# SiLU straight from PSUM, units of the mixture at odd steps, routing spread over steps 11 to 21

## The edit

SiLU reads each of a unit's two g tiles in PSUM and writes `g_act`; the copy is gone, and so is the semaphore `g_ready`. Both g tiles are made on the unit's first step, SiLU runs on the second, and h stays on the fourth and fifth. Units begin at steps 5, 9 and 15 of a segment's 16, so that they are 4, 6 and 6 steps apart (5 or 6 before). In routing the search for the best two is cut into one step each, the making of the slots is parted from the reading of the rank tile, and the parts lie on steps 11 to 21 (10 to 14 before). Scatters lie on steps 20 to 30 (16 to 30 before), gathers on 41 to 51 (41 to 56 before).

```diff
--- before.py
+++ after.py
@@ -46,20 +46,21 @@
 PLAIN = tuple(n for n in range(N) if n not in TURNED)
 
 
-FINISH = {2: ("turn", 0), 3: ("turn", 1), 5: ("out", 0)}
+FINISH = {2: ("turn", 0), 3: ("turn", 1), 6: ("out", 0)}
 PREPARE = {0: ("u", 1), 3: ("z", 0), 4: ("z", 1), 8: ("xdbl", 0), 10: ("dt", 0), 11: ("dt", 1)}
 GATE, SESSION, ROWS_OUT, SOFT, SUM, SKIP, ODD = 1, 6, 10, 12, 13, 13, 14
 B_TURN, DTU_TURN = 9, 15
 EARLY_U = 14
 NEXT_TURN = {29: 0, 30: 1, 45: 2, 46: 3}
-ROUTE = {12: ("best", 0), 13: ("comb", 0)}
-ROUTE_TILES = {10: [("x1T", 0), ("x1T", 1)], 11: [("logits", 0)], 13: [("rank", 0)]}
-WEIGH = {46: 0, 50: 1, 54: 2, 58: 3}
-MIX = {51: 0, 58: 1}
+ROUTE = {15: ("best", 0), 16: ("best", 1), 19: ("slots", 0), 21: ("comb", 0)}
+RATIO = 18
+ROUTE_TILES = {11: [("x1T", 0), ("x1T", 1)], 13: [("logits", 0)], 17: [("rank", 0)]}
+WEIGH = {46: 0, 50: 1, 52: 2, 58: 3}
+MIX = {51: 0, 59: 1}
 NORMS = {
-    6: [("stats", -1, 1)], 7: [("spread", -1, "mid")], 8: [("root", -1, "mid"), ("newton", -1, "mid")], 9: [("apply", -1, 1)],
-    59: [("stats", 2, 0), ("stats", -2, 2)], 60: [("spread", 0, "ends")], 61: [("root", 0, "ends")],
-    62: [("newton", 0, "ends")], 63: [("apply", -2, 2)], 2: [("apply", 1, 0)],
+    7: [("stats", -1, 1)], 8: [("spread", -1, "mid")], 9: [("root", -1, "mid"), ("newton", -1, "mid")], 10: [("apply", -1, 1)],
+    60: [("stats", 2, 0), ("stats", -2, 2)], 61: [("spread", 0, "ends")], 62: [("root", 0, "ends"), ("newton", 0, "ends")],
+    63: [("apply", -2, 2)], 2: [("apply", 1, 0)],
 }
 
 
@@ -72,11 +73,11 @@
     return table
 
 
-SCATTER = spread_out(16, 17, 18, 18, 20, 20, 22, 22, 24, 24, 26, 26, 28, 28, 30, 30)
-GATHER = spread_out(41, 42, 42, 44, 44, 46, 46, 48, 50, 50, 52, 52, 54, 54, 56, 56)
-SP_EVENTS = {1: ("store", -3), 12: ("res_load", 0), 52: ("xn_load", 2)}
-UNIT_STARTS = (36, 41, 47, 52, 57, 63, 68, 73, 79, 84, 89, 95)
-AROUND = (32,) + UNIT_STARTS + (100,)
+SCATTER = spread_out(20, 20, 21, 22, 22, 23, 24, 24, 25, 26, 26, 27, 28, 28, 29, 30)
+GATHER = spread_out(41, 42, 42, 43, 44, 44, 45, 46, 46, 47, 48, 48, 49, 50, 50, 51)
+SP_EVENTS = {1: ("store", -3), 13: ("res_load", 0), 52: ("xn_load", 2)}
+UNIT_STARTS = (37, 41, 47, 53, 57, 63, 69, 73, 79, 85, 89, 95)
+AROUND = (33,) + UNIT_STARTS + (101,)
 
 
 def start_of(u):
@@ -96,13 +97,13 @@
 for u in range(-1, UNITS + 1):
     ffn_at(start_of(u) + 2, "fold", u, 0)
 for u in range(UNITS):
-    ffn_at(start_of(u) + 2, "silu", u)
-    ffn_at(start_of(u + 1) + 4, "y_store", u)
+    ffn_at(start_of(u) + 1, "silu", u)
+    ffn_at(start_of(u + 1) + 3, "y_store", u)
     for j in range(2):
         if 2 * u + j < TILES:
             ffn_at(start_of(u - 2) + 3 + j if u > 1 else start_of(-1) - 1 + 2 * u + j, "xs_load", 2 * u + j)
             ffn_at(start_of(u - 1) - 1 + j, "tile_load", 2 * u + j)
-            ffn_at(start_of(u) + j, "g", 2 * u + j, 0)
+            ffn_at(start_of(u), "g", 2 * u + j, 0)
             ffn_at(start_of(u) + 3 + j, "h", 2 * u + j, 0)
 
 SCRATCH_TILES = ("u", "z", "xdbl", "dt", "turn", "out", "xnT", "x1T", "logits", "rank", "fold", "g", "h", "bT", "dT", "drv", "mix")
@@ -156,7 +157,7 @@
     following = ((seg + 1) // NSEG, (seg + 1) % NSEG)
     back = 0 if k else 1
     left = [(t, t[1] - back, back) for t in tiles_at((k - 1) % STEPS) if t[0] != "drv"]
-    evacs = [("evac", off, t, back) for t, off, back in left if t[0] not in BY_VECTOR]
+    evacs = [("evac", off, t, back) for t, off, back in left if t[0] not in BY_VECTOR and t[0] != "g"]
     takes = [("take", off, t, back) for t, off, back in left if t[0] in BY_VECTOR]
     decays = [("decay0", *at(k + 2))] + evacs
     if (k + 1) % N in PLAIN:
@@ -164,8 +165,8 @@
     events = [("row_load", *at(k + 3))]
     if local == N - 1:
         events.append(("uc0", *following))
-    if ROUTE.get(k - 1, ("",))[0] == "best":
-        decays.insert(1, ("ratio", -1))
+    if k == RATIO:
+        decays.append(("ratio", -1))
     decays[1:1] = [e for e in NORMS.get(k, []) if e[0] == "root"]
     if (k + 2) % N in TURNED:
         decays[1:1] = [("decay1", *at(k + 2)), ("turned_drive", *at(k + 2))]
@@ -460,7 +461,6 @@
         xs_loaded = [sem(f"xs_loaded_{i}") for i in range(RING)]
         w_loaded = [sem(f"w_loaded_{i}") for i in range(W_RING + ROWS)]
         y_stored = [sem(f"y_stored_{i}") for i in range(2)]
-        g_ready = sem("g_ready")
         raw_loaded, raw_ready, raw_copied, cut_ready, rest_cut, half_ready, low_cut, bias_stored, zeroed = (
             sem(n) for n in ("raw_loaded", "raw_ready", "raw_copied", "cut_ready", "rest_cut", "half_ready", "low_cut", "bias_stored", "zeroed"))
         consts_ready = sem("consts_ready")
@@ -904,10 +904,13 @@
 
             def silu(q, u):
 
-                n = len(tiles_in(u))
                 for i in tiles_in(u):
-                    bank_wait(act, TILE_AT["g", q, i])
-                act.activation(g_act[:, 0:n], g_act[:, 0:n], ACT.Silu).then_inc(g_ready, 1)
+                    nth, prior = TILE_AT["g", q, i], tile_before(q, i)
+                    if ("h", *prior) in TILE_AT:
+                        bank_wait(act, TILE_AT["h", *prior])
+                    act.wait_ge(scratch_ready, nth + 1)
+                    ins = act.activation(g_act[:, i % 2, :], scratch[:, nth % BANKS, :], ACT.Silu)
+                    ins.then_inc(scratch_free[nth % BANKS], 1)
 
             def z_silu(b, off, s):
 
@@ -988,11 +991,6 @@
                 elif name == "logits":
                     act.activation(logits[:], bank[:, 0:BLK * E].rearrange("p (i e) -> p i e", i=BLK),
                                    ACT.Copy).then_inc(left, 1)
-                elif name == "g":
-                    before = tile_before(q, s)
-                    if ("h", *before) in TILE_AT:
-                        bank_wait(act, TILE_AT["h", *before])
-                    act.activation(g_act[:, s % 2, :], bank, ACT.Copy).then_inc(left, 1)
                 elif name == "fold":
                     if s > 0:
                         n = len(tiles_in(s - 1))
@@ -1298,7 +1296,7 @@
 
             def hidden(nth, q, i):
 
-                dve.wait_ge(g_ready, q * UNITS + i // 2 + 1)
+                bank_wait(dve, TILE_AT["g", q, i])
                 before = tile_before(q, i)
                 if ("h", *before) in TILE_AT:
                     dve.wait_ge(scratch_ready, TILE_AT["fold", before[0], before[1] // 2 + 1] + 1)
@@ -1345,11 +1343,14 @@
                 dve.scalar_tensor_tensor(place[:], begins[:].rearrange("p (o e) -> p o e", o=1).to_broadcast([P, BLK, E]),
                                          float(P), bank[:, 0:BLK * E].rearrange("p (i e) -> p i e", i=BLK),
                                          ALU.mult, ALU.add).then_inc(scratch_free[nth % BANKS], 1)
+
+            def tiles_of(b, q):
+
+                bank_wait(dve, TILE_NO[b, ("rank", -1, 0, 0)])
                 link(dve.tensor_tensor(passed[:], tile_no[:].rearrange("p (i o) -> p i o", o=1).to_broadcast([P, TILES, E]),
                                        ends[:].rearrange("p (o e) -> p o e", o=1).to_broadcast([P, TILES, E]), ALU.is_ge))
                 link(dve.tensor_reduce(expert_f[:], passed[:], AX_X, ALU.add))
                 dve.tensor_scalar(expert[:, q % 2, :], expert_f[:], float(E - 1), None, ALU.min)
-                bank_wait(dve, nth)
                 dve.tensor_tensor(first[:], first[:], place[:], ALU.mult)
                 link(dve.tensor_tensor(second[:], second[:], place[:], ALU.mult))
                 dve.tensor_reduce(slots_f[:, 0, :], first[:], AX_X, ALU.add)
@@ -1365,11 +1366,13 @@
                 link(dve.tensor_reduce(vmax[:], mask[:], AX_X, ALU.max))
                 link(dve.tensor_tensor(mask[:], mask[:], spread_over(vmax), ALU.is_equal))
 
-            def best_two(b):
+            def best_one(b):
                 left_wait(dve, b, ("logits", -1, 0, 0))
                 link(dve.tensor_tensor(logits[:], logits[:], bg[:].rearrange("p (o e) -> p o e", o=1)
                                           .to_broadcast([P, BLK, E]), ALU.add))
                 first_best(b, logits, m1, first)
+
+            def best_two(b):
                 link(dve.scalar_tensor_tensor(work[:], first[:], NEG, logits[:], ALU.mult, ALU.add))
                 first_best(b, work, m2, second)
                 dve.tensor_tensor(gap[:], m2[:], m1[:], ALU.subtract).then_inc(gap_ready, 1)
@@ -1417,7 +1420,9 @@
                                                     gate[:, s % 2, 2 * g:2 * g + 2, :], ALU.mult)
                         ins.then_inc(gated, 1)
                     elif name == "best":
-                        best_two(b)
+                        (best_two if arg[0] else best_one)(b)
+                    elif name == "slots":
+                        tiles_of(b, q)
                     elif name == "comb":
                         shares(q)
                 if b == 0:
```

## The computation

```python
# Mamba, once forwards and once on the reversed rows; B, C have 16 states
u = silu(conv(x @ in_u)); z = x @ in_z
dt = softplus(...); h = exp(dt * A) * h + dt * B * u; y = sum over states of h * C
out = ((y + u * D) * silu(z)) @ out_w
x = layernorm(x + x + out_fwd + out_bwd)
# mixture of experts on each row
gate_logits = x @ Wg + bg
top_vals, top_idx = top_k(gate_logits, 2); w = softmax(top_vals)
h = x @ W0 + b0
g = silu(x @ W1 + b1)
y = (h * g) @ W2 + b2
out = layernorm(x + sum over the two experts of w * y)
```

## Baseline

| | |
|---|---|
| median of 3 runs | 2549.82 us (2549.61 to 2551.94) |
| profiled execution, time / span | 2544.19 us / 2542.3 us |
| PE busy | 2121.4 us, 83% |
| POOL busy | 1971.4 us, 78% |
| ACT busy | 1944.0 us, 76% |
| DVE busy | 1882.2 us, 74% |
| PE clock granted, mean | 0.921 |
| DVE idle before the h product L1305 | 224.1 us, of it 208.0 on PE L805 |
| ACT idle before the copy of g L995 | 207.1 us, of it 204.2 on PE L805 |
| POOL idle before the gathers L1179 | 150.9 us, of it 103.3 on the store of y |

### Its profile

How to read it: one execution, slowest core, us unless ns; L and a number is a source line. 1 busy time by engine, 2 the same in 40 slices (tenths; PEclk the granted TensorE clock), 3 DMA queues, 4 the chain that set the end, 5 groups by cost and what they waited for, 6 DMA issues and landing times. The chain is left out here.

```text
span 2542.3 us, 41619 instructions
## 1 busy us (share of the span) xinstructions
PE 2121.4 (83%) x12906; PEld 1573.5 (62%) x12906; DVE 1882.2 (74%) x2557; ACT 1944.0 (76%) x3638; POOL 1971.4 (78%) x1394
## 2 busy tenths in 40 slices
PE   6787767988889888888888888888888898888994
PEld 3555545666666666666666566666666676667762
DVE  3999987887877787776877788777777778785211
ACT  6888866887887878888787978878788887776342
POOL 4999988777988779886889769887798878894312
PEclk8898788998999989998999989999899989999996
DMA  5444435665566656566566655665566666665762
GB/s 174 165 159 162 152 119 192 206 211 174 190 222 201 191 194 207 182 215 181 190 205 210 195 184 185 220 212 179 188 209 201 209 197 195 201 203 170 217 198 67
DMA packets 325644, 478.42 MB, mean 188 GB/s; under 512 B 32024, under 2 KB 207408, under 8 KB 325424
## 3 DMA queue, kind: packets, MB, share of 16 engines
q1 hardware_dynamic: 317232, 458.97, 56.7%
q0 software_dynamic: 8192, 16.79, 2.1%
HBM read 445.82 MB, written 29.83 MB: 187 GB/s over the span
## 5 line engine op out<-in xcount | busy, mean ns | idle before, releaser
L1102 POOL TENSOR_TENSOR state<-state,rows_bc 128x1024 f32<-128x1024 f32 x512 | 1204.5, 2360 | 122.0 <-DVE last L1291 107.2
L663 PE MATMUL y_acc<-ident,state 128*128 128x128 f32 x4096 | 572.2, 286 | 125.2 <-POOL state L1102 124.7
L663 PEld LDWEIGHTS y_acc<-ident,state 128*128 128x128 f32 x4096 | 489.9, 148 | 179.7 <-POOL state L1102 152.9
L1283 DVE TENSOR_TENSOR_SCAN state<-decay,last,drive 128x512 f32<-128x512 f32 x400 | 501.5, 1274 | 108.0 <-ACT decay L852 52.6
L1283 DVE TENSOR_TENSOR_SCAN state<-decay,drive 128x512 f32<-128x512 f32 x400 | 477.7, 1215 | 90.1 <-ACT decay L852 74.0
L1091 POOL TENSOR_TENSOR drive<-dtu,rows_bc 128x512 f32<-128x512 f32 x288 | 367.8, 1277 | 74.8 <-DMA rows_bc<-bc_rows 70.4
L805 PE MATMUL scratch<-xsT,w 128*128 128x128 f32 x2704 | 403.1, 293 | 0.0
L805 PEld LDWEIGHTS scratch<-xsT,w 128*128 128x128 f32 x2704 | 337.6, 196 | 88.5 <-issue 88.5
L840 ACT ACTIVATE decay<-dt,a_neg 128x512 f32<-128x512 f32 x512 | 361.4, 713 | 20.3 <-POOL dt L1109 19.2
L1260 DVE TENSOR_TENSOR drive<-dtu,rows_bc 128x512 f32<-128x512 f32 x512 | 348.9, 681 | 3.2 <-DMA rows_bc<-bc_rows 0.3
L696 PE MATMUL scratch<-xnT,in_u 128*128 128x512 f32 x512 | 270.4, 677 | 58.5 <-DVE place L1345 32.6
(11 more groups left out here) (153 smaller groups left out, 2981.8 us busy)
## 6 DMA issues: line engine op xcount, KB each, us to landing
rows_bc<-bc_rows SPq DMA_DIRECT2D x512, 512.0 KB, 4.4
w<-in_W SPq DMA_DIRECT2D x522, 256.0 KB
xs<-x_sorted SPq DMA_DIRECT2D x184, 64.0 KB, 3.9
y_sorted<-ys SPq DMA_DIRECT2D x88, 128.0 KB, 3.9
rows_bc<-in_W SPq DMA_DIRECT2D x30, 256.0 KB
xn<-in_x SPq DMA_DIRECT2D x8, 512.0 KB, 7.7
res<-in_x SPq DMA_DIRECT2D x8, 512.0 KB, 6.3
out<-x SPq DMA_DIRECT2D x8, 512.0 KB, 5.2
```

What stands on the lines that cost most here:

```text
L663: mm = pe.matmul(y_acc[:, i, h * P:(h + 1) * P], state[:, k % 4, h, i * P:(i + 1) * P], ident[:], start=False, stop=(n == N - 1), is_trans ...
L1102: pool.tensor_tensor(state[:, k % 4], state[:, k % 4], rows_bc[:, row(q, k), 1:2, :].to_broadcast([P, NH, CH]), ALU.mult).then_inc(product ...
L1283: dve.tensor_tensor_scan(state[:, k % 4, h, :], decay, drive, last[:, n, h:h + 1] if s % NC else 0.0, ALU.mult, ALU.add).then_inc(scan_rea ...
```

## On the chip

The kernel now needs 1.8% more time.

| | before | after |
|---|---|---|
| median | 2549.72 us (2541.89 to 2551.94, 4 runs) | 2592.77 us (2585.53 to 2603.26, 4 runs) |
| profiled span | 2542.3 us | 2593.4 us |
| PE, POOL, ACT, DVE busy | 2121.4, 1971.4, 1944.0, 1882.2 us | 2162.1, 1977.9, 1853.9, 1935.3 us |
| PE clock granted, mean | 0.921 | 0.898 |

The ratio is 1.0178, 95% interval 1.0135 to 1.022: the change makes the kernel 43 us slower.

A forecast was written before the change was run, and what follows sets the result against it. The prediction held that the scan paces the kernel where the change acts. It summed 45 (routing) + 15 (SiLU) - 8 (POOL and the gather) = 52 us, giving 2498 us, 8 times in 10 between 2455 and 2540.

The forecast's parts named there:

- the step that failed: Routing on DVE: steps put between producer and reader remove the waits, 5 to 6 us back per sequence, some 45 us for eight.
- The loss: Three steps around routing take 24.2 us where they otherwise take 13.6, so about 10 us are lost in every sequence.
- the term that was mis-sized: Denser scatters and gathers on POOL, last y stored later against its waiting gather: 1 us lost per sequence, 8 in all.
- SiLU and the units: On ACT, g's copy goes and SiLU moves to steps without a turned drive: about 92 us less work, 15 us counted.
- The way to the other side: Three tiles on a unit's first step hold PE and banks; DVE stalls 1 us in each of 96 units: 2570 us; slower 0.10.
- The denser scatters: POOL, busy for 27.35 of 29 us while scattering, gets denser scatters and gathers; counted within the 8 us against the change.

## Looking back

### Why the prediction was wrong

**The main cause.** The change holds one gain and two losses, each about as large, and made the kernel 43 us slower in sum (2592.77 against 2549.72). The units on odd steps with SiLU from PSUM save 51 to 54 us: with them alone, and the store of y ahead of the loads in its queue, the kernel took 2492.62 us, against 2546.74 for the kernel before and 2543.34 for it with the same order of the queue. What the change moves besides, the routing spread over steps 11 to 21 above all, but also the norms, scatters and gathers, costs 48.5 us of that again (2541.12 us for the whole change with the store ahead). Norm, routing and scatters moved alone on the kernel before cost 61 us (2606.42 against 2545.26). The wait of POOL's first gather for the last y costs the other 52 us (2592.77 with the store behind the loads, 2541.12 ahead of them).

**Routing: the step that failed.** The prediction read DVE's idle time of 3.73 us before the logits and three steps of 24.2 us as a loss, and expected 5 to 6 us back per sequence from taking the pieces apart. It got 9.4 us more instead (71.2 against 61.9 us for steps 10 to 21, with norm, routing and scatters moved alone). Two things in this step were wrong, and both are read from the traces.

First, the idle time was not the routing's to give back. In the kernel before DVE waits on both sides of the search, ahead of it for the logits and behind it for the turned drive, an input of the scan that PE makes; its timeline in the fifth sequence:

```profile
1200.79 0.23 DVE L1370 TENSOR_TENSOR logits<-logits,bg 128x64 f32<-128x64 f32 x1 [4.32 <-ACT logits L989]
...
1207.42 1.22 DVE L1283 TENSOR_TENSOR_SCAN state<-turned_decay,scratch 128x512 f32<-128x512 f32 x1 [2.11 <-PE scratch L747]
```

With the pieces taken apart the wait for the logits is gone, but DVE then stands for 9.25 us on step 13 until the turned drive comes. That is about the 4.32 and 2.11 us with the 3.3 us of the search between them: the search had filled a hole that stays when it is taken out. Over steps 10 to 21 DVE's idle time is 12.3 us per sequence in the kernel before, 12.5 in the kernel after and 13.5 with the routing apart alone.

Second, the chains were taken to cost the same wherever they stand. The DVE timeline had been read without POOL's. In the kernel before the chain of the search runs just where POOL has nothing to do; POOL's timeline in the fifth sequence, whose chain lies at 1200.79 to 1204.1, shows it:

```profile
1197.63 2.35 POOL L1102 TENSOR_TENSOR state<-state,rows_bc 128x1024 f32<-128x1024 f32 x1
1208.17 2.37 POOL L1109 TENSOR_TENSOR dt<-pre,dt 128x1024 f32<-128x1024 f32 x1 [8.18 <-ACT dt L942]
...
1220.58 2.35 POOL L1102 TENSOR_TENSOR state<-state,rows_bc 128x1024 f32<-128x1024 f32 x1 [5.16 <-DVE last L1291]
```

POOL idles for 8.18 us during the search and for 5.16 us during the slots, which lay ahead of the operation that POOL waits for. Two engines' idle times lay on top of each other there. Taken apart, the pieces stand behind the scans, where POOL has started its 2.36 us product, and the small operations with two inputs in SBUF last until it ends: on average the comparison with the second best takes 1.80 us instead of 0.23, the running sum of tile counts 1.82 instead of 0.17, the tile numbers 1.47 instead of 0.34. Of the 136 small routing operations in question (17 in each of eight sequences: those with two inputs in SBUF, and one `tensor_scalar`) 16 last longer than the rest in the kernel before and 53 in the kernel after, and each of these ends within 0.26 us of the end of a POOL operation. In all DVE is busy for 53.8 us longer with the routing apart alone. In steps 10 to 21 that is 8.1 of the 9.4 us that they take longer, and idle time is the rest; in the kernel after it is 9.0 of 9.2 us.

This is the rule of the Trainium skill, SBUF — State Buffer, section "Who interferes with whom": a DVE instruction with two SBUF inputs contends with a GpSimd instruction that reads SBUF (GpSimd is POOL here), and the one that comes second is blocked until the first is done. The trace agrees: five long operations of one sequence in the kernel after end within 0.2 us of the end of the POOL product beside them, four of them with two inputs in SBUF and one a `tensor_scalar`, which that section names among those that can take the shared pair in a two-port mode. `tensor_reduce`, which it says never contends on trn2, stays at 0.22 us. The prediction had 2.27 us for an operation on 128x8 numbers in its own window of the trace, and passed over it.

That the longer DVE operations make the kernel longer by as much is read from the trace, where DVE is the engine that the others wait for; no run took the contention away and left the rest. One run warns against taking it for a rule: with the routing put back into one piece, but one step later than before, DVE was busy for 35 us less than in the kernel after, and the kernel took 2594.59 us against 2592.77, as DVE idled more. PE's waits for the choice and the places are no further cost: 38.2 us in the kernel before, 34.8 in the kernel after, 38.8 with the routing apart alone. The scatters and the norm were moved in the same run as the routing, so their own share is not separated; steps 22 to 41, which hold most of the denser scatters, took 88.1 us there against 88.0.

The loss had also been mis-measured. The step that ends at 904.11 was put at 10.1 us, from the second scan at 895.19 and 1.2 us for the first. The first scan began at 890.37, as the 3.60 us of waiting for a decay lie between the two: the step took 13.7 us and the three 27.8. By the prediction's own measure some 14 us lay there and not 10, and for all that nothing came back.

**The gather: the term that was mis-sized.** The prediction saw that the last y is stored later against the gather that waits for it, and took 1 us per sequence, scatters included. It is 8.2 us (304.1 us for a sequence, the mean of the third to seventh, with the store behind the loads, 295.9 with it ahead): step 42 went from 3.0 to 11.0 us, and with only the order of the queue changed it was 3.6. The diff moves two things that lead there, and no run parts them. The last fold moved from step 38 to 39, and the first unit's h tile from step 39 to 40. The second matters because the loads of weights wait for it, and the store stands behind them in the same queue. The prediction followed the data from fold to copy to store, and not what the queue had ahead of the store. That this is the work of the change is shown by the same edit on the kernel before, where it gives no clear difference (2543.34 against 2546.74 us). Behind the stall PE is slow for a while: its granted clock is 0.50 after 6.83 us of idleness, and PE is busy for 2162.1 us with the wait and 2140.4 us without it, for the same 12906 matmuls. Steps 43 to 45 take 3.3 us more with the wait than without, but steps 46 to 63 take 2.5 us less, so little of that is left in the time.

**SiLU and the units: right, and too small.** The prediction took 92 us less work on ACT (90 measured) and counted 15 us of it. Units and SiLU together give 51 to 54 us. Steps 0 to 9, where no part of the search and no gather stands, fall from 47.6 to 40.6 us. DVE's wait for PE before h products fell from 208.0 to 174.7 us in the kernel with the units alone. What of it is the missing copy and what the odd unit starts was not separated.

**The way to the other side** was named as stalls of 1 us on each unit's first step, through three tiles at once; that did not happen, as the units alone were faster. The denser scatters did no harm that can be seen either: POOL is busy for 92% there, against 94% before.

### What to carry to other kernels

Before an engine's idle time is called a loss, lay the other engines' timelines beside it, and ask what the engine would wait for next if this wait were gone: the gap may stay. Work that stands in it may be cheap because another engine idles too, and moved next to that engine's instructions it can take several times as long. When a step of a pipeline that stores something is moved, follow the queue that issues the store and what each entry ahead of it waits for, not only the data; a wait in an engine that issues in order stops everything behind it. And when a change moves several things and the time hardly moves or falls back, measure the parts: here a gain of some 50 us was covered by two losses of about the same size.

### What the runs showed of the hardware

A DVE operation on 128x8 numbers, the scan of tile counts, took 0.17 us alone and 1.82 us on average beside a POOL product of 128x1024, ending with it; `tensor_scalar` on 128x8 took 2.34 us on average in the kernel after, and 0.16 us with the routing in one piece one step later than before. The large scans, with one of two large inputs in PSUM, showed no such stretching in any run (1.18 to 1.29 us for 128x512).
